# Five rearrangements ahead of the first scan of a four-layer kernel

**Profile.** How to read it: one execution, slowest core, us unless ns; L and a number is a source line. 1 busy time by engine, 2 the same in 40 slices (tenths; PEclk the granted TensorE clock), 3 DMA queues, 4 the chain that set the end, 5 groups by cost and what they waited for, 6 DMA issues and landing times. The chain is left out here.

```text
span 1703.3 us, 47640 instructions
## 1 busy us (share of the span) xinstructions
PE 1387.1 (81%) x16714; PEld 1068.3 (63%) x16714; DVE 1232.4 (72%) x6993; ACT 827.1 (49%) x3110; POOL 316.4 (19%) x616
## 2 busy tenths in 40 slices
PE   5889884444569977997799995998998589999865
PEld 4377653333446655665566885888885467777755
DVE  5347769999999999998998324666665556676754
ACT  3547853333345554555454225666664644444322
POOL 1015531111121112112110103222221311111111
PEclk8979995555569987997799998999999798999755
DMA  3000001110013311331134499676631300000000
GB/s 132 0 1 2 2 2 51 51 51 2 2 33 107 110 54 45 110 104 45 56 109 151 166 268 257 191 217 173 201 99 50 87 2 3 3 13 5 15 15 14
DMA packets 102838, 127.64 MB, mean 75 GB/s; under 512 B 6108, under 2 KB 79432, under 8 KB 97352
## 3 DMA queue, kind: packets, MB, share of 16 engines
q1 hardware_dynamic: 101744, 122.20, 23.5%
q0 software_dynamic: 272, 2.10, 0.6%
q10 hardware_dynamic: 584, 0.31, 0.1%
HBM read 70.06 MB, written 54.53 MB: 73 GB/s over the span
## 5 line engine op out<-in xcount | busy, mean ns | idle before, releaser
L1004 PE MATMUL bank<-s_tanh_hi,coup_hi 128*128 128x16 f16 x2048 | 137.2, 176 | 159.8 <-ACT s_tanh_hi L994 158.6
L1004 PEld LDWEIGHTS bank<-s_tanh_hi,coup_hi 128*128 128x128 f16 x2048 | 91.2, 102 | 263.1 <-ACT s_tanh_hi L994 257.1
L911 POOL TENSOR_SCALAR s_p_scaled<-s_p 128x32 f32<-128x32 f32 x128 | 37.3, 292 | 574.2 <-DVE s_p L894 553.0
L994 ACT ACTIVATE s_tanh_hi<-s_s 128x32 f16<-128x32 f32 x256 | 58.8, 230 | 165.6 <-DVE s_s L828 161.8
L1004 PE MATMUL bank<-s_tanh_lo,coup_hi 128*128 128x16 f16 x2048 | 135.9, 176 | 2.0
L1506 ACT ACTIVATE prob<-bank,neg_max 128x128 f32<-128x128 f32 x256 | 90.7, 367 | 94.5 <-DVE neg_max L1546 94.5
L1004 PE MATMUL bank<-s_tanh_hi,coup_lo 128*128 128x16 f16 x2048 | 127.3, 171 | 0.0
L660 PE MATMUL bank<-x_hi,w_hi 128*128 128x512 f32 x256 | 121.8, 476 | 0.0
L1570 DVE TENSOR_TENSOR o_lo<-bank,o_hi 128x512 fp32r<-128x512 f32 x64 | 44.3, 692 | 92.1 <-ACT o_hi L1517 92.1
L1792 PE MATMUL bank<-h_hi,w_h_hi 128*128 128x16 f16 x1536 | 91.1, 172 | 22.0 <-DVE h_hi L2012 21.9
L1004 PEld LDWEIGHTS bank<-s_tanh_lo,coup_hi 128*128 128x128 f16 x2048 | 89.1, 101 | 31.8 <-DVE s_tanh_lo L822 0.6
(11 more groups left out here) (310 smaller groups left out, 4446.2 us busy)
## 6 DMA issues: line engine op xcount, KB each, us to landing
queries<-tile_stage SPq DMA_DIRECT2D x64, 256.0 KB, 2.3
keys<-tile_stage SPq DMA_DIRECT2D x64, 256.0 KB, 2.3
values<-tile_stage SPq DMA_DIRECT2D x64, 256.0 KB, 2.4
v<-values SPq DMA_DIRECT2D x64, 256.0 KB, 6.1
q_raw<-queries SPq DMA_DIRECT2D x10, 1024.0 KB, 9.8
k<-keys SPq DMA_DIRECT2D x10, 1024.0 KB, 12.1
x<-in_L_cond_qkv_w_dram SPq DMA_DIRECT2D x6, 1024.0 KB, 5.0
x<-queries SPq DMA_DIRECT2D x6, 1024.0 KB, 9.6
```

What stands on the lines that cost most here:

```text
L911: G.tensor_scalar(p_scaled, p, P_IN_P, None, MUL).then_inc(pool_done, 1)
L994: A.activation(th_hi[:, :], s, ACT.Tanh, scale=scale).then_inc(hi_ready, 1)
L1004: ins = nc.tensor.matmul(coupled[:, B * m:B * m + B], w[:, o:o + P], th[:, B * c:B * c + B], start=(first and c == 0 and m == 0), stop=(la ...
```

**Starting point.**

| | us |
|---|---|
| median of three runs (lowest, highest) | 1704.08 (1702.93, 1705.53) |
| profiled execution: its own time | 1705.08 |
| profiled execution: span of the trace | 1703.3 |
| TensorE matmul busy in the span | 1387.1 (81%) |
| VectorE busy | 1232.4 (72%) |
| ScalarE busy | 827.1 (49%) |
| GpSimd busy | 316.4 (19%) |

**Reference program.**

```python
# layer 0: emb = cond, 16 heads of 16
scale, shift = split(emb @ W_emb + b_emb)
xn = rms_norm(x, g_norm) * (1.0 + scale) + shift
q, k, v = heads(xn @ W_qkv)
q = rms_norm(q, g_q); k = rms_norm(k, g_k)
attn = softmax(q @ k.T * d ** -0.5)
o = attn @ v
x = x + o + o @ W_out
# layer 1: Runge-Kutta, four derivatives a time step, driven by x
dq = q - q**3 / 3 - p + drive + tanh(q) @ coupling.T + bias
x = x + scan(cond, cond, x)
# layer 2 (transformer block); ada is needed from its first norm on
shift1, scale1, gate1, shift2, scale2, gate2 = split(cond @ ada_w + ada_b, 6)
x1 = layer_norm(x) * (1.0 + scale1) + shift1
...
# layer 3: a GRU over the 128 times
```

**Patch.** The reciprocals of a slot's sums are listed one slot later, between the copies. The products of `ada` and their evacuation move from the start of `attend0` to stages 6 to 18 of the scan, with the load of `ada_w` (1.5 MB) issued at the scan's start into space of `stage`; ScalarE evacuates them. In `project0` the mean squares lag from unit 9 on and resume at unit 12 with a lag of four. In `prepare` the odd groups of `xm` go to ScalarE. `drive` is made in eight pieces, each behind its own part of `x1`.

```diff
 # prepare
+            act.wait_ge(gains_made, 1)
+            for n in range(1, 2 * NB, 2):
+                act.wait_ge(xn_full, n + 1)
+                c = n // NB
+                for i in range(BB):
+                    b = BB * (n % NB) + i
+                    last = A.activation(g.xm[:, c, b, :], bank[6 + n % 2][:, P * i:P * i + P], ACT.Identity,
+                                        scale=g.gain0[:, c, b:b + 1], bias=g.shift0[:, c, b:b + 1])
+                last.then_inc(xn_out[1], 1)
...
-            for n in range(2 * NB):
+            for n in range(0, 2 * NB, 2):
                 dve.wait_ge(xn_full, n + 1)
...
-                last.then_inc(xn_out, 1)
+                last.then_inc(xn_out[0], 1)
...
-                    pe.wait_ge(xn_out, n - 1)
+                    pe.wait_ge(xn_out[n % 2], n // 2)
 # project0
                 last.then_inc(raw_full, 1)
-                if u:
+                if 1 <= u <= 8:
                     mean_square(u - 1)
-            mean_square(len(units) - 1)
+                elif u >= 12:
+                    mean_square(u - 4)
+            for u in range(12, len(units)):
+                mean_square(u)
 # attend0
-            pe.wait_ge(g.d_ada, 16)
-            for m in range(6 * C):
-                for c in range(C):
-                    last = M.matmul(bank[7][:, B * m:B * m + B], g.ada_w[:, c, P * m:P * m + P],
-                                    g.condT[:, c, :], start=(c == 0), stop=(c == C - 1))
-            last.then_inc(ada_full, 1)
...
-            dve.wait_ge(ada_full, 1)
-            for m in range(6 * C):
-                one = 1.0 if m // C in (1, 4) else 0.0
-                last = V.tensor_scalar(g.ada[:, m, :], bank[7][:, B * m:B * m + B],
-                                       g.vec[:, V_ADAB + m:V_ADAB + m + 1], one, ADD, ADD)
-            last.then_inc(ada_out, 1)
+            for m in (2, 8):
+                V.tensor_scalar(g.vec[:, V_ADAB + m:V_ADAB + m + 2], g.vec[:, V_ADAB + m:V_ADAB + m + 2], 1.0, None, ADD)
...
+                if 1 <= w <= U // 2:
+                    inverse(2 * w - 2)
                 if w >= 2:
                     turned(2 * w - 4)
-                if w < U // 2:
-                    inverse(2 * w)
+                if 1 <= w <= U // 2:
+                    inverse(2 * w - 1)
                 if w >= 2:
                     turned(2 * w - 3)
-                if w < U // 2:
-                    inverse(2 * w + 1)
...
-            for m in range(C):
-                act.wait_ge(y_out, NB * (m + 1))
-                A.activation(g.drive[:, 0:T, m, :], g.x1[:, :, m, :], ACT.Identity,
-                             bias=g.drive_b[:, m:m + 1], scale=DT / 2)
+            for i in range(C * NB):
+                m, n = divmod(i, NB)
+                bs = slice(BB * n, BB * n + BB)
+                act.wait_ge(y_out, i + 1)
+                A.activation(g.drive[:, 0:T, m, bs], g.x1[:, :, m, bs], ACT.Identity, bias=g.drive_b[:, m:m + 1],
+                             scale=DT / 2)
 # plan, scan1 (ADA_AT = 6)
+    for m in range(6 * C):
+        pe[ADA_AT + m] = ("ada", m)
+        act[ADA_AT + m + 1] = ("ada", m)
...
+            sp.dma_start(ada_w, a["L2_cond_ada_w"].rearrange("(c p) n -> p c n", p=P)).then_inc(g.d_ada, 16)
             w = a["L2_cond_qkv_w"].rearrange("(c p) n -> p c n", p=P)
...
+            def modulation(m):
+                act.wait_ge(ada_full, m + 1)
+                A.activation(g.ada[:, m, :], g.bank[6 + m % 2][:, B * m:B * m + B], ACT.Identity,
+                             bias=g.vec[:, V_ADAB + m:V_ADAB + m + 1]).then_inc(ada_out, 1)
...
+                elif kind == "ada":
+                    m, = of
+                    if m == 0:
+                        pe.wait_ge(g.d_ada, 16)
+                    if m >= 2:
+                        pe.wait_ge(ada_out, m - 1)
+                    for c in range(C):
+                        ins = nc.tensor.matmul(g.bank[6 + m % 2][:, B * m:B * m + B], ada_w[:, c, P * m:P * m + P],
+                                               g.condT[:, c, :], start=(c == 0), stop=(c == C - 1))
+                    ins.then_inc(ada_full, 1)
```

More of the change, by code:

```diff
@@ L48 @@
 W_AT = 20
+ADA_AT = 6
 V_GNORM, V_BEMB, V_BIAS1, V_ADAB, V_QKB, V_OUTB, V_B1, V_B2, V_GQ, V_GK, V_BIH, V_BHH, V_VB, V_ROWS = (
@@ L102, in prepare @@
     small_out = sem("small_out")
-    xn_full, xn_out = sem("xn_full"), sem("xn_out")
+    xn_full, xn_out = sem("xn_full"), [sem(f"xn_out{i}") for i in range(2)]
+    gains_made = sem("gains_made")
     x_full, x_out = sem("x_full"), sem("x_out")
@@ L119, in _ @@
             sp.dma_start(g.w_out0[:, :, :], by_chunk(a["L0_cond_W_out"])).then_inc(g.d_w0, 16)
-            sp.dma_start(g.ada_w[:, :, :], by_chunk(a["L2_cond_ada_w"])).then_inc(g.d_ada, 16)
         @block.gpsimd
@@ L216, in _ @@
             for c in range(C):
-                n = chain(V.tensor_scalar(g.gain0[:, c, :], gain[:, c, :],
-                                          g.vec[:, V_GNORM + c:V_GNORM + c + 1], None, MUL))
+                last = V.tensor_scalar(g.gain0[:, c, :], gain[:, c, :], g.vec[:, V_GNORM + c:V_GNORM + c + 1], None, MUL)
+            last.then_inc(gains_made, 1)
             dve.wait_ge(rstd_ready, 1)
@@ L223, in _ @@
                                 MUL).then_inc(xn_ready, 1)
-            chain.wait(n)
-            for n in range(2 * NB):
+            dve.wait_ge(gains_made, 1)
+            for n in range(0, 2 * NB, 2):
                 dve.wait_ge(xn_full, n + 1)
@@ L425, in attend0 @@
     w_made, y_full, y_out = sem("w_made"), sem("y_full"), sem("y_out")
-    ada_full, ada_out = sem("ada_full"), sem("ada_out")
     bias_made, w_copied = sem("bias_made"), sem("w_copied")
@@ L465, in weigh @@
                 pe.wait_ge(t_out, 2 * w + 2)
-                if b == 1:
-                    pe.wait_ge(ada_out, 1)
                 if w % 2 == 0 and b >= 2:
@@ L722, in scan1 @@
     stage = sb("tile_stage", [P, RING, 512])
+    ada_w = stage[:, :, :].rearrange("p u x -> p (u x)").rearrange("p (c n) -> p c n", c=C)
+    ada_full, ada_out = sem("ada_full"), sem("ada_out")
     w_raw = g.x2_flat[:, 0:C * H2 * D2].rearrange("p (c n) -> p c n", c=C)
@@ L913, in _ @@
                 n, at = divmod(j - TB - 7, TB)
+                if n == 0 and at == 0:
+                    pool.wait_ge(ada_out, 6 * C)
                 for k in ((0,), (1, 2), (3,))[at] if n >= 0 and at < 3 else ():
@@ L986, in piece @@
                     evacuate(*of)
+                elif kind == "ada":
+                    modulation(*of)
             act.wait_ge(qb_made, 1)
@@ L2120, in layers @@
                 g.w_qkv0 = sb(layer0, "w_qkv0", [P, C, 3 * D])
-                g.ada_w = sb(layer0, "ada_w", [P, C, 6 * D])
                 g.xT = sb(layer0, "xT", [P, C, B, T])
```

**Estimate beforehand.** Blocks ahead of the scan run one behind the other, so each one's gain counts in full: 13 + 9.2 + 4.7 + 4.4 + 1.4 - 3.3 = 29.4 us off 1704.1 gives about 1675 us, between 1666 and 1687 us.

**Outcome.** Change in run time: -1.6%.

The changed kernel takes 1675.33 us (median of four runs, 1674.92 to 1675.96) against 1704.45 us of the kernel before on the same chip: a ratio of 0.9839, with a 95% interval of 0.9827 to 0.9852, or 29.1 us less. The profiled execution has a span of 1673.2 us, 30.1 us under the 1703.3 us of before.

A forecast was written before the change was run, and what follows sets the result against it.

The forecast's parts named there:

- the main step: Layer 0's attention: VectorE stops waiting 0.63 us per reciprocal, TensorE becomes the limit, slot falls from 3.75 to about 3.3 us.
- reciprocals a slot later: Layer 0's attention: 0.4 to 0.45 us saved in some 31 slots, 13 us gained.
- modulation's products out of the attention block: Attention block's start: products holding TensorE 9.24 us before the first scores move away, about 9.2 us gained.
- mean squares lag: Projection: lagging mean squares fill TensorE's 4.60 us wait for the squares; 4.7 us gained with slow matmuls behind it.
- half of `xm` on ScalarE: Input preparation: VectorE's 10.47 us for xm, shared with ScalarE, become about 6; 4.4 us gained.
- `drive` in eight pieces: Ahead of the scan: the last drive of 2.00 us shrinks to a quarter of its elements, 1.4 us gained.
- modulation's products in the scan: Scan: twelve pieces of 0.77 us enter a 0.61 us TensorE gap; 0.2 to 0.35 us overhang each, 3.3 us lost.
- The feared way to a slower kernel: Attention: transposes wait for GpSimd's late scaling, 32 slots grow 1.2 us each, about 1726 us; slower by over 0.2%: 0.03.

**Why the prediction was right.**

The time is right, to 0.3 us by luck, and the main step is right too: the largest part of the gain, about half, comes from layer 0's attention, where VectorE no longer waits for the exponentials before it takes a slot's reciprocals. With that one move undone the start of the scan falls back by 16.1 us, half of the 33.2 us that the whole change gains up to there; made alone in the kernel of before it brings 15.6 us by the medians, of which its trace places 13.2 us in the attention block. Term by term, up to the scan's start, against what the first two traces showed (the mean squares by the run that undoes them):

| term | predicted us | measured us |
|---|---|---|
| reciprocals a slot later | 13 | 15.8 (13.2 when made alone) |
| modulation's products out of the attention block | 9.2 | 10.1 |
| mean squares lag | 4.7 | 6.0 |
| half of `xm` on ScalarE | 4.4 | 0.1 (up to 2.2 in other executions) |
| `drive` in eight pieces | 1.4 | 1.3 |
| sum up to the scan | 32.7 | 33.3 |
| modulation's products in the scan | -3.3 | 0.0 |

- **Attention.** The step was that VectorE, held 0.63 us a slot by exponentials not yet done, would run through, and that TensorE would then set the slot at about 3.3 us. TensorE does set it, without a gap, but at 3.11 to 3.22 us instead of 3.75 us, its groups of products overlapping by up to 0.1 us. That holds at the full clock. At the block's start TensorE waits 3.15 us for the first exponentials, and from 104.8 to 114.3 us its granted clock is 0.51; the first five slots take 17.5 us together, 3.5 us each. With the later reciprocals as the only change the clock was 0.51 for 21 us, the first five slots took 20.1 us (18.7 us before), and the gain in the block was 13.2 us instead of 15.8 us: the 13 us of the forecast are what the move brings there by itself. The feared way to a slower kernel, GpSimd's scaling arriving late, did not come: TensorE waited for it 0.8 us in the whole block.
- **Modulation.** The 9.24 us of TensorE were read rightly. Besides, the first scores had run behind them at the lower clock: over those products and scores the granted clock was 0.54 before, near the 1.2 GHz level; in the changed kernel the scores' window shows 1.00, the 2.4 GHz level, and 32 of their instructions take 1.72 us instead of 3.10 us. The windows show it (the clock is the number behind GpSimd's busy time), of the kernel before:

```profile
...
106.00:120.00 14.00, 12.21 (x80) 11.88 (x80) 4.27 (x19) 2.04 (x12) 0.51 (x2) 0.54 0.00 1
...
```

and of the changed kernel, from the attention block's start:

```profile
...
99.90:102.00 2.10, 1.72 (x32) 1.53 (x32) 2.03 (x8) 0.17 (x1) 0.26 (x1) 1.00 0.00 0
...
```

  The page "TensorE: Matmul & The Clock Gate" of the Trainium skill, section "Part 1: The HAM clock gate", says that the array's clock is halved unless recent activity releases it; the traces agree on the two levels, with these numbers, but do not show activity as the reason: at 0.54 TensorE was busy for 12.21 of 14.00 us, and in the changed kernel it was busy without a gap from 104.8 to 114.3 us at 0.51.
- **Mean squares.** The mechanism held. The term was set too small: it counted the wait of 4.60 us and almost nothing for the slow matmuls behind it. With the lag alone undone the wait of 4.60 us came back, the two mean squares behind it took 1.88 us instead of 1.02 us and four products behind those 2.87 us instead of 1.88 us, and the attention block started 6.0 us later from the same beginning. The wait itself comes from ScalarE's change of function: a table load of 1.28 us and two long exponentials of 3.71 us together stand ahead of the squares for which TensorE waits. The page "ScalarE: Activation LUTs" of the Trainium skill, section "What ACT_TABLE_LOAD costs", gives about 1283 ns for the load; the trace agrees with 1.28 us.
- **The input `xm`: this step failed.** The prediction shared 10.47 us of VectorE between two engines and counted 4.4 us. But the work had used two banks of PSUM, the memory that TensorE writes to, in turn, and after the sharing each engine has one of them. VectorE empties its bank (1.36 us), waits for TensorE to fill it again, and so takes 2.2 to 2.6 us a group, while alone with both banks it had taken 1.3 us. Two engines at little more than half the pace gain little: the work took 9.87 us instead of 10.47 us where TensorE's clock fell meanwhile (0.51 from 28.6 us on), and 8.87 us in an execution where the clock stayed at 1.00. With four banks, two for each engine, it took 6.12 us, the last group ended at 30.96 us instead of 34.82 us, and the scan started 4.1 us sooner: the 4.4 us were there, the change just did not reach them. Of the difference about 2.8 us are the banks and 1.0 us the clock. Besides, what little `xm` gained in the first trace (the projection starts 0.82 us sooner) came to 0.10 us at the first copy of its result out of PSUM; in two other executions with this sharing the copy came 0.6 and 2.2 us sooner than before.
- **The scan: this step failed as well.** The prediction charged 0.2 to 0.35 us for each of the modulation's twelve products that moved into the scan, because 0.77 us do not fit into a gap of 0.61 us. They do not have to. They took 1.01 us each there, and yet cost nothing. A stage's last group of products also waits for the low half of the tanh, which VectorE makes later than the high half. The first group, 0.1 us late, still leaves the second done by then, and the last one starts 0.63 us after the tanh with the new work and without it. Four time steps took 19.81 us with the products and 19.79 us without.

The two failed steps nearly cancel (4.3 us too much gain, 3.3 us too much loss), and the three terms that came out larger add 5.0 us, 2.6 us of it by the clock in the attention block. So the forecast of 29.4 us was about 4 us short of what the parts give, 33.3 us, by which the kernel should have come out near 1671 us. That the first measurement shows 1675.33 us, the predicted value, is luck. Two differences past the scan's start, neither traced to the change, made it up: behind the scan the first trace of the changed kernel took 783.6 us against 778.5 us before, a loss of 5.1 us, and in the scan itself it took 658.5 us against 660.5 us (658.4 to 660.5 us over all eight traces); 33.2 - 5.1 + 2.0 is the 30.1 us by which the span fell. A second trace of the changed kernel took 779.0 us behind the scan, and the medians of its two sets of four runs are 29.1 and 35.7 us under before. What decides between the two values of that stretch, beyond the lower granted clock in the slower one, was not settled; within each set the runs agree within 1.1 us.

**What to carry to other kernels.**

An engine that works through its list in order should not be made to wait for a result that nobody needs for another slot: listing a short dependent instruction one slot later took about half a microsecond from each of 32 slots here, once the engine that became the limit had its full clock. When two engines share the emptying of banks, count banks per engine: splitting the work and not adding banks mostly trades one engine's pace for the round trip of a single buffer. A gap that is a little too short for extra work may still be free, if the chain has a later wait that absorbs the overhang; look for every wait of the stage, not only for the first.

**What the runs showed of the hardware.**

- The same program took 783.6 and 779.0 us for the same instructions behind the scan, with a mean granted clock of 0.80 and 0.84 in the part in which TensorE was least busy and 0.80 and 0.81 in the GRU. Over the eight traces of this case the stretch took 778.5, 779.1, 778.8, 779.0, 783.6, 783.8, 783.7 and 788.6 us. The page "TensorE: Matmul & The Clock Gate" of the Trainium skill, section "What's actually happening", says that the number of slow matmuls varies from run to run of one kernel; these traces agree in kind: the granted clock of the same part differs, with 4.6 us between two executions.
- A block that began 0.82 us sooner won 0.10 us: the projection's first eight products took 5.59 us there and 5.15 us before, with a granted clock of 0.65 and 0.71 over them. An earlier start is not worth its full length where it falls into a stretch at the lower clock.
- At the lower clock the later reciprocals alone gained nothing: the first five slots of the attention block took 20.1 us with them (granted clock 0.51 from 113 to 134 us) and 18.7 us without (0.50 from 117 to 131 us). At 1.00 a slot took 3.1 to 3.2 us with them and 3.75 us without.
